# A router's eight columns appended to an expert pair's matmuls

## The chip, the cores and the metric

The kernel runs on one core of one Trainium2 chip. Its engines are TensorE (PE, with its weight loads as PEld), VectorE (DVE), ScalarE (ACT), GpSimd (POOL) and SyncE (SP, which issues the DMAs). The metric is the device time of one execution in microseconds, the median of several runs. Lower is better.

## The reference

The input is 32 audio clips of 40,000 samples. Each becomes 250 tokens of 192 features through a mel front end, and then passes four residual blocks: an attention block, a top-2 mixture of 8 experts, a second attention block, and a routed two-layer block. The change touches only the mixture of experts:

```python
x = layernorm(h)
scores = einsum('bsh,eh->bse', x, router_w) + router_b        # 8 router columns
probs = softmax(scores)
top_probs, expert_ids = top_k(probs, 2)
y = einsum('bsh,edh->bsed', x, expert_w) + expert_b           # 8 experts of 192 columns
w = top_probs / (sum(top_probs) + 1e-9)
h = h + sum over the two chosen experts of w * y
```

All 8 experts are computed for every token; the weights of the six that are not chosen are zero.

## The kernel before

**Steps and stages.** The work on a clip is cut into stages A, L, B, C, X, N, D, E and O, which run in different steps of a software pipeline: step j works on stage A and L of clip j, on B of clip j-1, on C (the router and its top-2) and X (the experts) of clip j-2, on N of clip j-3, on D (second attention) of clip j-4, on E (routed block) of clip j-5 and on O (output) of clip j-6. There are 38 steps. Steps 0 to 7 and 32 to 37 are written out; steps 8 to 31 run in a loop whose body holds two steps, so it has 11 back edges.

**Order.** Every engine has its own queue, whose order is written by hand in the function `step` of that engine. An engine works strictly down its queue, and semaphores link the queues. Nothing is planned at run time.

**Tokens and passes.** A clip's 250 tokens are two halves of 125, called t = 0 and 1. Float32 products are made from float16 parts in five matmul passes (`passes`, L745): the activations as a high part and a low part (`y1_s`, plus `y1_g` with the bias rows), the weights as a high and a low part. `token_major` (L755) makes the five matmuls of one half with the tokens as the stationary operand and the weights as the moving columns.

**Around the router, on PE (L801 to L963).** In a step PE makes the transposes of `xn`, `y0` and `y1`, the output matmuls of stage O, the front end's matmuls, the ten matmuls of q and k (L884), then the router: ten matmuls of 8 columns (five for each half, L894) into `bank_c`. Next come the transposes of `y3` for stage E (L902, after `ve_out`), expert groups 0 and 1 (L904, one pair of experts, 384 columns, one half each, into `bank_x0` and `bank_x1`), the mix of stage B (L910), the scores of stage D (L921, after `ve_qk`), the switch of stage E (ten matmuls of 8 columns, L931, after `ve_y3s`), the embedding (L941) and expert groups 2 and so on to 7. Group g works on half g % 2 of the experts' pair g // 2. A group from 2 on may overwrite its bank when the combine of the group two before it is done (`ve_combined`).

**Around the router, on DVE (L1108 to L1204).** DVE makes the low parts of `xn_s` and of `y1_s`, normalizes `y3`, makes the output rows (L1137, `ve_out`), the low part of the log mel rows (L1144), and then the top-2: two `max` over the router's 8 columns, `neg_top`, two `max_index`, `pick_hot` (L1148 to L1164). Then follow the low part `qk_tl` (L1168, `ve_qk`), six small operations from `denom` to `mix_w` (L1173 to L1192) which need ACT's exponentials of the top values, the low parts of `y3_s` (L1196, `ve_y3s`), and the first `combine` (L1204): h2 gets the outputs of two experts, each times its column of `mix_w`, for both halves. The other three combines come later in the step.

**Around the router, on ACT.** ACT copies `qk_th` from its bank (L592), makes the two exponentials of the top-2 (L597, after `ve_top`), then copies `y3_s` and `y3_g` (L602, L603), and then works on stage N.

**Banks.** There are eight PSUM banks of 512 float32 columns. `bank_c` holds the transposes of `y1`, then the router's 16 columns, then the hidden units of stage E, for which PE waits until `max_index` has read the router's columns (`ve_pick`, L978).

Of the kernel before, what the change touches and what calls it, by code (L numbers as in the profile page):

```python
# [41 lines left out]
ALU = mybir.AluOpType  # L42
ACT = mybir.ActivationFunctionType
F32 = mybir.dt.float32
F16 = mybir.dt.float16
# [5 lines left out]
TOKENS = 1 + (AUDIO - FRAME) // HOP  # L51
T = TOKENS // 2
BINS = FRAME // 2 + 1
MEL, MFCC = 40, 13
C = 192
CH = C // 2
QUERIES = 64
EXPERTS = 8
# [15 lines left out]
EXPERT_SCALE = 64.0  # L74
# [4 lines left out]
VALUE_SCALE = 64.0  # L79
EMBED_SCALE = 64.0  # L80
PAIR = 2 * C

STAGES = {"A": 0, "L": 0, "B": 1, "C": 2, "X": 2, "N": 3, "D": 4, "E": 5, "O": 6}
LAST = STAGES["O"]
# [4 lines left out]
def tower(nc, x, dft, ident, iota, mel_w, dct_w, embed_w, attn_w, router_w, expert_w, wq, wk, wv,  # L89
# [4 lines left out]
    with ExitStack() as ctx:  # L94
        def sb(name, shape, dt=F32):
            return ctx.enter_context(nc.sbuf_tensor(name, shape, dt))
# [4 lines left out]
        def sem(name):  # L101
            return ctx.enter_context(nc.semaphore(name))
# [13 lines left out]


        router_f = sb("router_f", [128, 2, EXPERTS])
        router_h = sb("router_h", [128, 4, EXPERTS], F16)
        expert_f = sb("expert_f", [128, 2, EXPERTS * C])  # L120
        expert_h = sb("expert_h", [128, 4, EXPERTS * C], F16)
        w1_f = sb("w1_f", [128, 2, EXPERTS * HID])
        w1_h = sb("w1_h", [128, 4, EXPERTS * HID], F16)
        wv_f = sb("wv_f", [128, 2, C])
# [40 lines left out]
        h1 = [sb(f"h1_{i}", [T, 2, C]) for i in range(2)]  # L165
# [4 lines left out]
        y1_s = [sb(f"y1_s{i}", [128, 3, TOKENS], F16) for i in range(2)]  # L170
        y1_g = [sb(f"y1_g{i}", [128, TOKENS], F16) for i in range(2)]
        top = sb("top", [T, 2, 8])
# [11 lines left out]
        h2 = [sb(f"h2_{i}", [T, 2, C]) for i in range(2)]  # L184
# [15 lines left out]
        qk_th = sb("qk_th", [128, 2, TOKENS], F16)  # L200
        qk_tl = sb("qk_tl", [128, 2, TOKENS], F16)
# [34 lines left out]
        bank_c = ps("bank_c", [128, 512])  # L236
        bank_d = ps("bank_d", [128, 512])
        bank_d2 = ps("bank_d2", [128, 512])
        bank_e = ps("bank_e", [128, 512])
        bank_x = [ps(f"bank_x{i}", [128, 512]) for i in range(2)]  # L240

        def halves(bank, rows, n):

            return bank[0:rows, 0:2 * n].rearrange("p (t n) -> p t n", t=2)
# [4 lines left out]
        s_split = sem("s_split")  # L249
# [5 lines left out]

        pe_frames, pe_dft, pe_mel, pe_embed = (sem(n) for n in ("pe_frames", "pe_dft", "pe_mel", "pe_embed"))
        pe_y0t, pe_scores_b, pe_mix_b, pe_proj_b = (sem(n) for n in ("pe_y0t", "pe_scores_b", "pe_mix_b", "pe_proj_b"))
        pe_y1t, pe_router, pe_expert = (sem(n) for n in ("pe_y1t", "pe_router", "pe_expert"))
        pe_clip, pe_y2t, pe_qk, pe_values, pe_scores_d, pe_probs_t, pe_mix_d = (
            sem(n) for n in ("pe_clip", "pe_y2t", "pe_qk", "pe_values", "pe_scores_d", "pe_probs_t", "pe_mix_d"))  # L260
        pe_y3t, pe_switch, pe_hot_t, pe_hidden, pe_out = (
# [4 lines left out]
        ac_y2, ac_xn, ac_xnt, ac_qk, ac_values, ac_probs_d, ac_probs_t = (  # L266
            sem(n) for n in ("ac_y2", "ac_xn", "ac_xnt", "ac_qk", "ac_values", "ac_probs_d", "ac_probs_t"))
# [3 lines left out]
        ve_mix_b, ve_h1, ve_y1, ve_top, ve_pick, ve_weigh, ve_mix_w, ve_pair, ve_combined = (  # L271
            sem(n) for n in ("ve_mix_b", "ve_h1", "ve_y1", "ve_top", "ve_pick", "ve_weigh", "ve_mix_w",
                             "ve_pair", "ve_combined"))
# [6 lines left out]
        ve_own = sem("ve_own")  # L280
# [43 lines left out]
        def first(j, n):  # L324

            return isinstance(j, int) and j == n

        def weights(dst, src, bias=None):

            if bias is None:  # L330
# [16 lines left out]
        LOADED = {g: 16 * len(loads) for g, loads in LOADS.items()}  # L347


        SPLITS = {1: [(router_f, router_h, EXPERT_SCALE, True, "experts"),  # L350
                      (expert_f, expert_h, EXPERT_SCALE, True, "experts")],
                  2: [(wv_f, wv_h, VALUE_SCALE, False, "values"), (qk_f, qk_h, 1.0, False, "attention")],
                  3: [(switch_f, switch_h, 1.0, True, "attention"), (w1_f, w1_h, HIDDEN_SCALE, True, "switch")]}
        OUT_WEIGHTS = 3

        MADE = {"C": 1, "X": 2, "D": 4, "E": 7}


        @block.sync
# [363 lines left out]
        def _(pe):  # L723
# [31 lines left out]
            def token_major(out_ap, *operands):  # L755

                five = passes(*operands)
                for n, (a_, w_) in enumerate(five):
                    last = pe.matmul(out_ap, a_, w_, start=(n == 0), stop=(n == len(five) - 1))  # L759
                return last  # L760
# [8 lines left out]
            def half(t):  # L769
                return slice(t * T, (t + 1) * T)  # L770
# [17 lines left out]

            def experts(x_, xp, g):

                t, pair = g % 2, g // 2
                if isinstance(x_, int) and x_ == 0 and g == 0:

                    pe.wait_ge(s_split, MADE["X"])

                if g >= 2 or old(x_, 1):
                    pe.wait_ge(ve_combined, 8 * x_ + g - 1)
                token_major(bank_x[g % 2][0:T, 0:PAIR], y1_s[xp], y1_g[xp], expert_h,
                            slice(pair * PAIR, (pair + 1) * PAIR), half(t)).then_inc(pe_expert, 1)

            def step(j, par, clip):  # L801
                a, l, b, c, x_, n, d, e, o = (clip(s) for s in "ALBCXNDEO")
# [74 lines left out]
                if d is not None:  # L877
# [6 lines left out]
                        last = feature_major(halves(bank_d, 128, TOKENS)[:, m, :], xn_s, None, qk_h,  # L884
                                             slice(m * 128, (m + 1) * 128), slice(0, TOKENS))
                    last.then_inc(pe_qk, 1)
                if c is not None:

                    if first(j, STAGES["C"]):

                        pe.wait_ge(s_split, MADE["C"])
                    pe.wait_ge(ve_y1s, c + 1)
                    for t in range(2):
                        last = token_major(bank_c[0:T, t * EXPERTS:(t + 1) * EXPERTS], y1_s[cp], y1_g[cp],  # L894
                                           router_h, slice(0, EXPERTS), half(t))
                    last.then_inc(pe_router, 1)
                if e is not None:

                    pe.wait_ge(ve_y3, e + 1)
# [73 lines left out]
                if e is not None:  # L973


                    pe.wait_ge(ac_mask, e + 1)
                    if c is not None:
                        pe.wait_ge(ve_pick, c + 1)  # L978
                    for m in range(2):
                        u = m  # L980
                        last = feature_major(halves(bank_c, 128, TOKENS)[:, m, :], y3_s, y3_g, w1_h,
                                             slice(u * 128, (u + 1) * 128), slice(0, TOKENS))
                    last.then_inc(pe_hidden, 1)
# [51 lines left out]
        def _(dve):  # L1035
# [32 lines left out]
                                             rdev[k][:, t:t + 1], ALU.subtract, ALU.mult)  # L1068
                return last

            def combine(x_, xp, pair):

                so_far = h2[xp] if pair else h1[xp]
                done = 8 * x_ + 2 * pair
                if pair:

                    dve.wait_ge(ve_combined, done)
                for t in range(2):
                    dve.wait_ge(pe_expert, done + t + 1)
                    dve.scalar_tensor_tensor(h2[xp][:, t, :], bank_x[t][0:T, 0:C],  # L1080
                                             mix_w[xp][:, t, 2 * pair:2 * pair + 1], so_far[:, t, :],
                                             ALU.mult, ALU.add).then_inc(ve_pair, 1)
                for t in range(2):
                    dve.wait_ge(ve_pair, done + t + 1)
                    dve.scalar_tensor_tensor(h2[xp][:, t, :], bank_x[t][0:T, C:2 * C],  # L1085
                                             mix_w[xp][:, t, 2 * pair + 1:2 * pair + 2], h2[xp][:, t, :],
                                             ALU.mult, ALU.add).then_inc(ve_combined, 1)

            def step(j, par, clip):
# [51 lines left out]
                if a is not None:  # L1141

                    dve.wait_ge(ac_log, a + 1)
                    dve.tensor_tensor(log_s[LOW_MEL:KE, :], log_mel[:, :], log_s[0:MEL, :],  # L1144
                                      ALU.subtract).then_inc(ve_log, 1)
                if c is not None:

                    dve.wait_ge(pe_router, c + 1)  # L1148
                    settled(dve)
                    for t in range(2):  # L1150
                        dve.max(top[:, t, :], bank_c[0:T, t * EXPERTS:(t + 1) * EXPERTS]).then_inc(ve_own, 1)
                    dve.wait_ge(ve_own, own + 2)
                    dve.tensor_scalar(neg_top[:, :], top[:, :, 0], -1.0 / EXPERT_SCALE, None,
                                      ALU.mult).then_inc(ve_top, 1)
                    for t in range(2):
                        dve.max_index(top_at[:, t, :], top[:, t, :],
                                      bank_c[0:T, t * EXPERTS:(t + 1) * EXPERTS]).then_inc(ve_own, 1)
                    own = own + 4

                    dve.wait_ge(ve_own, own)  # L1160
                    dve.tensor_tensor(pick_hot[:, :, :, :],
                                      iota_sb[0:T, :].unsqueeze(1).unsqueeze(1).to_broadcast([T, 2, 2, EXPERTS]),
                                      top_at[:, :, 0:2].unsqueeze(3).to_broadcast([T, 2, 2, EXPERTS]),
                                      ALU.is_equal).then_inc(ve_pick, 1)  # L1164
                if d is not None:

                    dve.wait_ge(ac_qk, d + 1)
                    dve.tensor_tensor(qk_tl[:, :, :], halves(bank_d, 128, TOKENS), qk_th[:, :, :],  # L1168
                                      ALU.subtract).then_inc(ve_qk, 1)
                if c is not None:  # L1170

                    dve.wait_ge(ac_top_exp, 2 * c + 2)
# [218 lines left out]
```

## Time and profile before

| | |
|---|---|
| median of 3 runs | 948.31 us |
| lowest and highest run | 945.21 and 952.06 us |
| span of the profiled execution | 949.7 us |
| busy: PE, DVE, ACT, POOL | 93%, 75%, 65%, 33% of the span |
| mean granted TensorE clock | 0.942 of 2.4 GHz |

The span is the time from the first to the last instruction of the one execution that the profiler recorded, and stands for that execution's own time. An engine's busy share is a mean over the whole span. A matmul's length in the timelines runs from its start to a modelled end, so matmuls in a row overlap in the listing; the difference of two starts tells what one costs in a row. Behind a row, `[0.56 <-PE bank_c L759]` says that the engine had been idle for 0.56 us and which instruction released it.

### The profile page before, as it was taken

The page shows a single profiled execution, that of the slowest core. Times are in us where ns is not written, and L with a number is a line of the kernel's source. Part 1 is how long each engine was busy: PE and PEld are TensorE (multiplying, and loading weights), DVE is VectorE, ACT ScalarE, POOL GpSimd, SP SyncE. Part 2 cuts the span into 40 slices and gives each one's busy share as a digit, 9 for nine tenths or more (in the row PEclk, how much of TensorE's full clock was granted, in tenths as well). Part 3 has the DMA queues.
Part 4 walks back from the last instruction along what each step waited for, and adds up shares of the span by engine and source line. Part 5 has one row for each costly group of instructions (what it writes and reads, how often), then busy time and mean ns, then how long its engine had stood idle before and what let it go on. Part 6 is the DMA issues. An engine that isn't in the chain of part 4 may idle for free.

```text
span 949.7 us, 21124 instructions
## 1 busy us (share of the span) xinstructions
PE 882.5 (93%) x6420; PEld 699.9 (74%) x6420; DVE 710.5 (75%) x2743; ACT 615.6 (65%) x1572; POOL 310.4 (33%) x661
## 2 busy tenths in 40 slices
PE   5488999999999999999999999999999999999975
PEld 3266788888787878868787887878788787887763
DVE  1386888888687878868787887878788687889651
ACT  4545577777575767757576775767667575766763
POOL 2113333333233333323333332333333233333330
PEclk9987999999898999989899999999989898999995
DMA  3100000000000000000000000000000000000000
GB/s 107 45 6 6 1 13 7 10 13 14 14 13 14 13 1 13 12 14 13 14 13 1 13 12 14 13 14 13 3 11 12 14 13 14 8 9 10 9 9 17
DMA packets 19362, 13.32 MB, mean 14 GB/s; under 512 B 9224, under 2 KB 18816, under 8 KB 19274
## 3 DMA queue, kind: packets, MB, share of 16 engines
q1 hardware_dynamic: 19274, 12.47, 5.0%
q14 instruction: 72, 0.59, 0.2%
q8 instruction: 16, 0.26, 0.1%
HBM read 6.32 MB, written 6.14 MB: 13 GB/s over the span
## 4 chain that ended last, share of the span: by engine, by line
PE 73%; DVE 11%; issue 8%; DMA 3%; ACT 3%; SPq 1%; DVEq 1%; POOL 0%; POOLq 0%; ACTq 0%
PE bank_x L759 21%; PE bank_c L766 7%; PE bank_d L921 5%; PE bank_d L766 5%; PE bank_d L759 4%; DMA expert_f<-in_expert_w 3%; PE bank_b L989 2%; PE bank_b L910 2%; PE bank_c L759 2%; PE bank_e L759 2%; PE bank_d L997 2%; DVE stats L1054 2%; PE bank_b L868 2%; PE bank_e L850 2%; PE bank_a L943 1%
## 5 line engine op out<-in xcount | busy, mean ns | idle before, releaser
L759 PE MATMUL bank_x<-expert_h,y_s 128*125 128x384 f16 x1024 | 228.0, 348 | 2.3 <-DVE h L1085 2.1
L759 PEld LDWEIGHTS bank_x<-expert_h,y_s 128*125 128x125 f16 x1024 | 141.9, 146 | 31.8 <-DVE h L1085 3.8
L415 POOL TENSOR_SCALAR var_eps<-moments 125x2 f32<-125x2 f32 x128 | 28.7, 224 | 393.9 <-DVE moments L1061 267.5
L1080 DVE SCALAR_TENSOR_TENSOR h<-bank_x,mix_w,h 125x192 f32<-125x192 f32 x256 | 96.6, 409 | 4.0 <-PE bank_x L759 2.3
L419 POOL TENSOR_TENSOR rdev<-var_eps,minus_half 125x2 f32<-125x2 f32 x128 | 92.2, 720 | 10.7
L1085 DVE SCALAR_TENSOR_TENSOR h<-bank_x,mix_w,h 125x192 f32<-125x192 f32 x256 | 93.8, 408 | 0.0
L759 PE MATMUL bank_x<-expert_h,y_g 97*125 97x384 f16 x256 | 88.5, 346 | 0.0
L1054 DVE BATCH_NORM_STATS2 stats<-h 125x6 f32<-125x192 f32 x256 | 79.4, 352 | 8.2 <-ACT h L624 3.9
L766 PE MATMUL bank_c<-y_s,w_h 128*128 128x250 f16 x512 | 74.0, 273 | 5.0 <-ACT units_h L658 3.4
L766 PE MATMUL bank_d<-xn_s,qk_h 128*128 128x250 f16 (+1 forms) x320 | 55.5, 295 | 14.0 <-DVE xn_s L1048 14.0
L624 ACT ACTIVATE h<-bank_a 125x384 f32<-125x384 f32 x32 | 15.7, 491 | 72.8 <-PE bank_a L943 72.8
L766 PEld LDWEIGHTS bank_d<-xn_s,qk_h 128*128 128x128 f16 (+1 forms) x320 | 27.2, 101 | 48.5 <-issue 23.3
L766 PEld LDWEIGHTS bank_c<-y_s,w_h 128*128 128x128 f16 x512 | 50.2, 103 | 13.8 <-ACT units_h L658 4.3
L1067 DVE TENSOR_SCALAR y<-h,moments,rdev 125x192 f32<-125x192 f32 x128 | 48.9, 415 | 5.9 <-POOL rdev L419 3.5
L850 PE MATMUL bank_e<-w_h,units_h 128*125 128x192 f16 x256 | 50.4, 256 | 1.2 <-ACT units_h L685 1.2
L592 ACT ACTIVATE qk_th<-bank_d 128x500 f16<-128x500 f32 x32 | 18.8, 587 | 49.1 <-PE bank_d L766 49.1
L568 ACT ACTIVATE power<-bank_a 102x250 f32<-102x250 f32 x32 | 12.2, 380 | 56.2 <-PE bank_a L861 56.1
L851 PE MATMUL bank_e<-w_l,units_h 128*125 128x192 f16 x256 | 48.5, 249 | 0.0
L447 POOL COPY h<-h 125x384 f32<-125x384 f32 x32 | 18.1, 566 | 93.0 <-DVE out_sb L1137 85.1
L1061 DVE BATCH_NORM_AGGREGATE moments<-stats 125x2 f32<-125x6 f32 x256 | 33.1, 167 | 19.2 <-issue 2.4
L497 POOL TENSOR_TENSOR units_l<-units,units_h 128x500 f16<-128x500 f32 x32 | 36.4, 1136 | 28.7 <-ACT units_h L685 28.7
L759 PE MATMUL bank_d<-wv_h,xn_s 128*125 128x192 f16 (+1 forms) x320 | 45.3, 260 | 0.0
(223 smaller groups left out, 2457.1 us busy)
## 6 DMA issues: line engine op xcount, KB each, us to landing
out<-out_sb SPq DMA_DIRECT2D x32, 187.5 KB
frame_sb<-in_x SPq DMA_DIRECT2D x32, 97.7 KB
expert_f<-in_expert_w SPq DMA_DIRECT2D x1, 768.0 KB
expert_f<-in_expert_w SPq DMA_DIRECT2D x1, 582.0 KB
w_sb<-in_w SPq DMA_DIRECT2D x1, 384.0 KB
w_f<-in_w SPq DMA_DIRECT2D x1, 256.0 KB
w_f<-in_w SPq DMA_DIRECT2D x1, 210.0 KB
wv_f<-in_wv SPq DMA_DIRECT2D x1, 192.0 KB, 28.9
```

The source lines that it names most:

```text
L419: pool.tensor_tensor(rdev[k][:, :], var_eps[k][:, :], minus_half[0:T, :], ALU.pow).then_inc(po_rdev[k], 1)
L497: pool.tensor_tensor(units_l[:, 2:4, :], units[:, 2:4, :], units_h[:, 2:4, :], ALU.subtract).then_inc(po_units, 1)
L759: last = pe.matmul(out_ap, a_, w_, start=(n == 0), stop=(n == len(five) - 1))
L766: last = pe.matmul(out_ap, w_, a_, start=(n == 0), stop=(n == len(five) - 1))
L850: pe.matmul(out_ap, units_h[:, u, half(t)], w2_h[:, u, :], start=(u == 0), stop=False)
L851: pe.matmul(out_ap, units_h[:, u, half(t)], w2_l[:, u, :], start=False, stop=False)
L921: last = pe.matmul(halves(bank_d, T, TOKENS)[:, t, :], q_, k_, start=(i == 0), stop=(i == len(five) - 1))
L1054: dve.bn_stats(stats[k][:, t, :], src[:, t, :]).then_inc(ve_own, 1)
L1061: last = dve.bn_aggr(moments[k][:, t, :], stats[k][:, t, :])
L1067: last = dve.tensor_scalar(dst[:, t, 0:C], src[:, t, :], moments[k][:, t, 0:1], rdev[k][:, t:t + 1], ALU.subtract, ALU.mult)
L1080: dve.scalar_tensor_tensor(h2[xp][:, t, :], bank_x[t][0:T, 0:C], mix_w[xp][:, t, 2 * pair:2 * pair + 1], so_far[:, t, :], ALU.mult, ALU.ad ...
L1085: dve.scalar_tensor_tensor(h2[xp][:, t, :], bank_x[t][0:T, C:2 * C], mix_w[xp][:, t, 2 * pair + 1:2 * pair + 2], h2[xp][:, t, :], ALU.mult ...
```

## The change

- The weights of the router become the last 8 columns of the array of expert weights (`expert_h` grows from 1536 to 1544 columns); the scaling and the splits into parts are the same operations on slices of it.
- The pairs of experts are worked in the order 3, 0, 1, 2. In the first two groups (one for each half) the columns are those of pair 3 and the router's 8, 392 columns in one bank of 512.
- PE's ten router matmuls, the semaphore `pe_router`, and the wait of the hidden matmuls on `ve_pick` go away; the wait on `ve_y1s` moves to the first expert group.
- On DVE the top-2 waits for the second expert group (`pe_expert`, 8c + 2) and reads columns 384 to 391 of the two experts' banks. `qk_tl` is placed ahead of the top-2. The combines take the pairs in the new order.

```diff
+ROUTER = EXPERTS * C
+PAIRS = (3, 0, 1, 2)
...
-        router_h = sb("router_h", [128, 4, EXPERTS], F16)
         expert_f = sb("expert_f", [128, 2, EXPERTS * C])
-        expert_h = sb("expert_h", [128, 4, EXPERTS * C], F16)
+        expert_h = sb("expert_h", [128, 4, ROUTER + EXPERTS], F16)
+        router_p = expert_h[:, :, ROUTER:ROUTER + EXPERTS]
+        expert_p = expert_h[:, :, 0:ROUTER]
...
             def experts(x_, xp, g):
-                t, pair = g % 2, g // 2
+                t, pair = g % 2, PAIRS[g // 2]
+                cols = slice(pair * PAIR, (pair + 1) * PAIR + (EXPERTS if g < 2 else 0))
...
+                if g == 0:
+                    pe.wait_ge(ve_y1s, x_ + 1)
                 if g >= 2 or old(x_, 1):
                     pe.wait_ge(ve_combined, 8 * x_ + g - 1)
-                token_major(bank_x[g % 2][0:T, 0:PAIR], y1_s[xp], y1_g[xp], expert_h,
-                            slice(pair * PAIR, (pair + 1) * PAIR), half(t)).then_inc(pe_expert, 1)
+                token_major(bank_x[t][0:T, 0:cols.stop - cols.start], y1_s[xp], y1_g[xp], expert_h,
+                            cols, half(t)).then_inc(pe_expert, 1)
...
-                if c is not None:
-                    if first(j, STAGES["C"]):
-                        pe.wait_ge(s_split, MADE["C"])
-                    pe.wait_ge(ve_y1s, c + 1)
-                    for t in range(2):
-                        last = token_major(bank_c[0:T, t * EXPERTS:(t + 1) * EXPERTS], y1_s[cp], y1_g[cp],
-                                           router_h, slice(0, EXPERTS), half(t))
-                    last.then_inc(pe_router, 1)
...
                     pe.wait_ge(ac_mask, e + 1)
-                    if c is not None:
-                        pe.wait_ge(ve_pick, c + 1)
...
-            def combine(x_, xp, pair):
+            def combine(x_, xp, nth):
-                so_far = h2[xp] if pair else h1[xp]
-                done = 8 * x_ + 2 * pair
-                if pair:
+                so_far = h2[xp] if nth else h1[xp]
+                done = 8 * x_ + 2 * nth
+                pair = PAIRS[nth]
+                if nth:
...
+                if d is not None:
+                    dve.wait_ge(ac_qk, d + 1)
+                    dve.tensor_tensor(qk_tl[:, :, :], halves(bank_d, 128, TOKENS), qk_th[:, :, :],
+                                      ALU.subtract).then_inc(ve_qk, 1)
                 if c is not None:
-                    dve.wait_ge(pe_router, c + 1)
+                    dve.wait_ge(pe_expert, 8 * c + 2)
                     settled(dve)
                     for t in range(2):
-                        dve.max(top[:, t, :], bank_c[0:T, t * EXPERTS:(t + 1) * EXPERTS]).then_inc(ve_own, 1)
+                        dve.max(top[:, t, :], bank_x[t][0:T, PAIR:PAIR + EXPERTS]).then_inc(ve_own, 1)
...
                         dve.max_index(top_at[:, t, :], top[:, t, :],
-                                      bank_c[0:T, t * EXPERTS:(t + 1) * EXPERTS]).then_inc(ve_own, 1)
+                                      bank_x[t][0:T, PAIR:PAIR + EXPERTS]).then_inc(ve_own, 1)
...
-                if d is not None:
-                    dve.wait_ge(ac_qk, d + 1)
-                    dve.tensor_tensor(qk_tl[:, :, :], halves(bank_d, 128, TOKENS), qk_th[:, :, :],
-                                      ALU.subtract).then_inc(ve_qk, 1)
```

## Rows read from the trace of the kernel before

**Rows 1.** The page, span and part 1: busy us (share of the span) xinstructions.

```profile
span 949.7 us, 21124 instructions
...
PE 882.5 (93%) x6420; PEld 699.9 (74%) x6420; DVE 710.5 (75%) x2743; ACT 615.6 (65%) x1572; POOL 310.4 (33%) x661
```

**Rows 2.** The page, part 4: the chain that ended last, by engine.

```profile
PE 73%; DVE 11%; issue 8%; DMA 3%; ACT 3%; SPq 1%; DVEq 1%; POOL 0%; POOLq 0%; ACTq 0%
```

**Rows 3.** Timeline of PE, one step: start, length, line, operation, xcount, [idle before].

```profile
549.53 0.40 PE L759 MATMUL bank_c<-router_h,y_s 128*125 128x8 f16 x4
...
550.07 0.20 PE L759 MATMUL bank_c<-router_h,y_g 97*125 97x8 f16 x1
...
550.13 0.41 PE L775 MATMUL bank_e<-ident_sb,y 125*128 125x125 f32 x2
...
552.06 0.33 PE L759 MATMUL bank_x<-expert_h,y_g 97*125 97x384 f16 x1
...
552.23 0.82 PE L910 MATMUL bank_b<-y,probs_b 125*128 125x193 f32 x4
...
554.47 0.40 PE L759 MATMUL bank_e<-switch_h,y_s 128*125 128x8 f16 x4
```

**Rows 4.** Timeline of DVE in the same step.

```profile
550.38 0.25 DVE L1151 MAX8 top<-bank_c 125x8 f32<-125x8 f32 x2 [0.56 <-PE bank_c L759]
...
552.85 0.17 DVE L1191 TENSOR_TENSOR mix_w<-pick_mix 125x16 f32<-125x16 f32 x1
552.95 0.41 DVE L1047 TENSOR_TENSOR y_s<-bank_e,y_s 128x250 f16<-128x250 f32 x1
553.37 0.42 DVE L1048 TENSOR_TENSOR y_s<-bank_e,y_s 64x250 f16<-64x250 f32 x1
...
554.48 0.73 DVE L1085 SCALAR_TENSOR_TENSOR h<-bank_x,mix_w,h 125x192 f32<-125x192 f32 x2
```

**Rows 5.** Timeline of ACT in the same step.

```profile
552.02 0.38 ACT L603 ACTIVATE y_g<-bank_e 64x250 f16<-64x250 f32 x1
```

**Rows 6.** Timeline of DVE, an early step that has no attention work.

```profile
66.29 0.25 DVE L1151 MAX8 top<-bank_c 125x8 f32<-125x8 f32 x2 [0.53 <-PE bank_c L759]
...
68.51 0.17 DVE L1191 TENSOR_TENSOR mix_w<-pick_mix 125x16 f32<-125x16 f32 x1
```

**Rows 7.** Waits over the span: us in total, times, longest us.

```profile
DVE xn_s L1047 <- issue: 38.1, 11, 3.7
...
PE bank_d L766 <- DVE xn_s L1048: 14.0, 13, 1.5
...
PE bank_e L775 <- DVE out_sb L1137: 6.7, 9, 1.7
```

**Rows 8.** Timeline of DVE at the loop's back edge, first and last of 11.

```profile
240.88 0.42 DVE L1047 TENSOR_TENSOR xn_s<-bank_d,xn_s 128x250 f16<-128x250 f32 x1 [3.49 <-issue]
...
795.13 0.42 DVE L1047 TENSOR_TENSOR xn_s<-bank_d,xn_s 128x250 f16<-128x250 f32 x1 [3.42 <-issue]
```

**Rows 9.** Timeline of PE, two steps that begin at a back edge.

```profile
355.83 0.65 PE L775 MATMUL bank_e<-ident_sb,y 125*128 125x125 f32 x2 [0.78 <-DVE out_sb L1137]
...
526.51 0.33 PE L759 MATMUL bank_x<-expert_h,y_g 97*125 97x384 f16 x1
...
528.92 0.40 PE L759 MATMUL bank_e<-switch_h,y_s 128*125 128x8 f16 x4
```

**Rows 10.** Windows: us, busy of five engines, granted clock, DMA share, GB/s.

```profile
352.00:355.40 3.40, 2.23 (x20) 1.46 (x20) 3.05 (x10) 1.09 (x3) 0.00 (x0) 1.00 0.02 5
...
355.40:358.80 3.40, 2.97 (x11) 2.46 (x12) 3.13 (x16) 2.15 (x9) 1.58 (x2) 0.50 0.19 39
...
541.90:567.50 25.60, 25.60 (x203) 20.72 (x201) 21.70 (x86) 18.68 (x49) 9.47 (x20) 1.00 0.05 12
...
898.00:915.00 17.00, 14.63 (x124) 11.11 (x123) 9.75 (x42) 11.96 (x29) 4.97 (x9) 1.00 0.05 13
```

**Rows 11.** Timeline of PE near the end, in the last of those stretches.

```profile
903.11 0.60 PE L766 MATMUL bank_c<-y_s,w_h 128*128 128x250 f16 x4 [1.09 <-ACT units_h L658]
```

More of the change, by code:

```diff
@@ L257, in tower @@
         pe_y0t, pe_scores_b, pe_mix_b, pe_proj_b = (sem(n) for n in ("pe_y0t", "pe_scores_b", "pe_mix_b", "pe_proj_b"))
-        pe_y1t, pe_router, pe_expert = (sem(n) for n in ("pe_y1t", "pe_router", "pe_expert"))
+        pe_y1t, pe_expert = (sem(n) for n in ("pe_y1t", "pe_expert"))
         pe_clip, pe_y2t, pe_qk, pe_values, pe_scores_d, pe_probs_t, pe_mix_d = (
@@ L347, in tower @@
         LOADED = {g: 16 * len(loads) for g, loads in LOADS.items()}
-        SPLITS = {1: [(router_f, router_h, EXPERT_SCALE, True, "experts"),
-                      (expert_f, expert_h, EXPERT_SCALE, True, "experts")],
+        SPLITS = {1: [(router_f, router_p, EXPERT_SCALE, True, "experts"),
+                      (expert_f, expert_p, EXPERT_SCALE, True, "experts")],
                   2: [(wv_f, wv_h, VALUE_SCALE, False, "values"), (qk_f, qk_h, 1.0, False, "attention")],
@@ L354, in tower @@
         OUT_WEIGHTS = 3
-        MADE = {"C": 1, "X": 2, "D": 4, "E": 7}
+        MADE = {"X": 2, "D": 4, "E": 7}
         @block.sync
```

## The prediction

> **What bounds the kernel now.** I read the page first. TensorE (PE) is busy for 93% of a span of 949.7 us, the next engine, VectorE (DVE), for 75% [rows 1], and PE holds 73% of the chain that ended last [rows 2]. Such shares are means over unlike steps, so I went on to one step of the loop. In the stretch from 541.9 to 567.5 us PE is busy for 25.60 of 25.60 us at a granted clock of 1.00 [rows 10]: in a plain step nothing but PE sets the time, and a wait on PE of any length is paid in full. The waits show what else there is: 11 times DVE stands still for about 3.4 us with no releaser, and PE then waits for DVE's `xn_s`, up to 1.5 us [rows 7]. These are the loop's back edges; DVE's first and last such gap lie 554.25 us apart [rows 8], so a round of two steps takes 55.4 us. I read the rest from the timelines of PE, DVE and ScalarE (ACT) around the router, in a plain step and in steps behind a back edge.
>
> **What leaves PE.** The router's ten matmuls start at 549.53 and the transposes behind them at 550.13 [rows 3]: 0.60 us of PE per step, in 32 steps. They were PE's own time, so this is a gain wherever PE does not wait right behind them.
>
> **What PE gets.** Ten expert matmuls become 392 columns instead of 384. No row has that shape. One expert matmul takes 0.17 us start to start (552.06 to 552.23) [rows 3], and 8/384 of ten of these is 0.03 us. The bounds are nothing (if weight loads hide it) and the 0.60 us that ten matmuls of 8 columns cost now. I take 0.03, because the row of the same operand and loads is nearest. The pair order itself moves no work; the new wait for `ve_y1s` stands before experts 0 in place of the router's, and the dropped wait of the hidden matmuls on `ve_pick` had been over long before. DMAs, POOL and SP issue the same instructions in the same order.
>
> **What moves on DVE.** The top-2 now waits for the second expert group, and DVE is a queue in program order: behind that wait stand the weights `mix_w`, then the low parts of `y3_s`, then the first combine. `qk_tl` stood behind it too; the change puts it ahead, so the attention scores keep their input. The low parts of `y3_s` are not moved ahead, and PE's switch matmuls wait for them. That is the term that decides.
>
> Its length: from the start of the max to that of `mix_w` 2.22 us in a step where `qk_tl` does not stand between (66.29 to 68.51) [rows 6]. From the start of `mix_w` to the end of the low parts 0.94 us (552.85 to 553.79) [rows 4]. Together 3.16 us. ACT's copy of `y3` now queues behind the softmax of the top-2, but ends 2.02 us behind the max (550.38 to 552.40) [rows 4, 5], before the 2.32 us at which DVE asks for it, so it adds nothing; if it were late it would lengthen the same wait. The old max starts 0.11 us behind the end of the router's last matmul (550.27 to 550.38) [rows 3, 4], and I use that for the new release.
>
> **A plain step.** The second expert group ended at 552.39 (552.06 and 0.33) [rows 3]. Without 0.60 and with 0.03 it ends at 551.82; the max starts at 551.93, the low parts end at 555.09. The switch started at 554.47 [rows 3], and would want to start at 553.90. So PE has 2.08 us of other work (the mix and the scores) where DVE needs 3.27: PE waits 1.19 us, and the step becomes 555.09 − 554.47 = 0.62 us longer. With about 0.05 us from a DVE end to a matmul's start I take 0.67. There are 16 such steps: 10.7 us.
>
> Is a second thing late? The first combine starts with the low parts' end, 1.3 us later than now, and frees the bank of experts 2 at about 556.2 (554.89 is the end of its half now [rows 4]); PE, pushed back itself, asks at 556.6. No further wait.
>
> **The 11 steps behind a back edge.** Here PE often waits for `out_sb` in front of the `y3` transposes, 9 times over the span [rows 7], 0.78 us in the one shown [rows 9]. Where it does, the router's 0.60 us buys nothing. In the other shown, the experts end at 526.84 and the switch starts at 528.92 [rows 9]; with a gain of nothing the low parts come at 526.84 + 0.11 + 3.16 + 0.05 = 530.16, which is 1.24 us later than now, and with a gain of 0.60 it is 0.64 us. I take 1.0: 11 us.
>
> **The five steps at the ends** (clips 0 to 2 without switch, the last two with fewer matmuls between). Less PE work covers the same chain; the price lies between nothing and about 2 us each. I take 0.8, near the loop's own: 4 us.
>
> **TensorE's clock.** Behind an idle of PE of this size the rows show the lower level: after the wait for `xn_s` and a router of 8 columns the granted clock is 1.00 from 352.0 to 355.4 and 0.50 from 355.4 to 358.8 [rows 10], that is 1.2 instead of 2.4 GHz, and every one of the 11 back edges has such a stretch. But near the end PE stood for 1.09 us between dense matmuls [rows 11] and the clock stayed at 1.00 from 898 to 915 [rows 10]. The new wait lies between both: dense score matmuls ahead of it, then switch matmuls of 8 columns. I let half of the 27 steps with a switch in the middle of the work meet one such stretch; 3.4 us at half speed lose 1.7 us of work each: 23 us. The bounds are none (0) and all (46 us). The Trainium skill ("TensorE: Matmul & The Clock Gate", "Why this matters for your kernels") asks only that the engine is not left idle for several microseconds between bursts; by that rule a wait of 1.2 us would cost no clock and the sum would be 26 us instead of 49. The back edges here speak against it.
>
> **Sum.** 10.7 + 11 + 4 + 23 = 49 us slower. Against the profiled span of 949.7 us that is 998.7; the median of the runs shown, 948.3, is 1.4 us below that span and inside their scatter (945.2 to 952.1), so I say 998 us.
>
> **Rivals.**
> (1) The wait appears, the clock holds: 949.7 + 26 = 976 us. For it speaks the idle near the end, against it all 11 back edges. Chance 0.23. It is also what the page's rule gives.
> (2) Every one of the waits drops the clock: 949.7 + 26 + 46 = 1022 us. The step's length shifts the place of the wait from step to step, so I hold all less likely than half. Chance 0.16.
> (3) The other side: DVE's chain is covered, PE never waits at the switch, and only the router's removal counts: 27 × 0.57 = 15 us gained, 934 us. It decides at the 2.08 us of PE work between the experts and the switch: the chain from the experts' end to the low parts would have to be shorter than that, and its rows say 3.27. Chance 0.06.
> (4) The eight columns cost as much as the old router (0.60 us a step) or the wait is half covered, so that both nearly cancel or add: within 1% in the second case, about 1015 us in the first. Chance of the second 0.06; the first lies inside the range.
>
> **How the numbers follow.** The forecast has 0.49, its rivals above 0.23, 0.16, 0.06 and 0.06. The time is that of the forecast, 998. The range has to hold (1) and (2) with the scatter: the low end is 976 less 0.2 us of chain in 29 steps and the scatter, 966; the high end 1022 plus 4 for the edges, 1026. Left out are (3), (4) and the far ends, under 2 in 10. About 1% is what a measurement of this kernel tells from no change: slower by more has 0.49 + 0.23 + 0.16 = 0.88, within it 0.06, faster 0.06.
>
> **What would show it.** In the profile after: an idle of about 1.2 us before the switch matmuls, put down to DVE's low parts of `y3_s`, in nearly every step; no idle before the scores; the experts' first two groups about 0.03 us longer in sum; the max released by the second expert group; a plain step of about 26.2 us at clock 1.00, or some 27.9 with a stretch at 0.50 behind the wait; more than the present 11 loop rounds' worth of such stretches. A wait at experts 2 in place of the switch, or none at all, would make the step on DVE, the one that decides, wrong.

## The result, and the profile after

The changed kernel takes 1047.8 us (median of four runs, 1042.8 to 1060.3) where the kernel before, run beside it, takes 948.0 (945.2 to 952.1). The ratio is 1.101, with a 95% interval of 1.096 to 1.107. One of the four runs, 1060.3, fell in a slower state, so the ratio and the differences below go by the other three, whose median is 1045.5. The prediction had the direction and the wait; the size, +49 us, came out at +100, above the top of its range, mostly because of the clock.

The page of the changed kernel, span and parts 1 and 4:

```profile
span 1043.7 us, 20462 instructions
PE 925.4 (89%) x6100; PEld 716.4 (69%) x6100; DVE 714.0 (68%) x2743; ACT 616.4 (59%) x1572; POOL 309.6 (30%) x661
PE 63%; DVE 18%; issue 10%; ACT 4%; DMA 3%; DVEq 1%; SPq 1%; POOL 0%; ACTq 0%; POOLq 0%
```

PE has lost its 320 router matmuls [rows 1], and yet its busy time grew by 42.9 us. Its idle time (span less busy) grew from 67.2 to 118.3, by 51.1. With the router's 32 times 0.60 us, 19 us, taken from PE's work, the same work takes some 62 us longer, and of the new idle 32 us are more than the router gave back. So there are two losses: PE waits more, and it works more slowly, the second being the larger. The mean granted clock fell from 0.942 to 0.891.

The waits, in us in total, times and longest us, say where the idle time is:

```profile
DVE top L1152 <- PE bank_x L762: 50.5, 32, 3.2
PE bank_e L762 <- DVE y_s L1043: 36.4, 30, 1.9
...
DVE xn_s L1042 <- issue: 38.6, 11, 3.7
...
PE bank_e L778 <- DVE out_sb L1133: 19.0, 16, 1.7
...
PE bank_d L769 <- DVE xn_s L1043: 14.6, 13, 1.5
```

Each clip's top-2 waits for an expert bank (first line), and PE then waits for the low parts of `y3_s` before the switch, 30 times, 36.4 us (second line). The DVE gaps at the back edges and the wait for `xn_s` stay as they were [rows 7]; the wait for `out_sb` grew from 6.7 us in 9 cases to 19.0 in 16.

The chain of waits through one step (start, us, what) shows the predicted queue in order:

```profile
356.60 1.68 PE bank_x L762 x10
358.37 0.09 DVE top L1152
...
359.06 0.48 ACT top_exp L600 x3
...
360.36 0.20 DVE pick_mix L1183
360.68 0.17 DVE y_s L1042
361.10 0.43 DVE y_s L1043
361.57 0.74 PE bank_e L762 x10
```

From the max (358.37) to the low parts' end (361.10 + 0.43 = 361.53) it takes 3.16 us, as predicted from [rows 4, 6]. In PE's timeline the switch's wait is the same in three steps in a row:

```profile
361.57 0.39 PE L762 MATMUL bank_e<-switch_h,y_s 128*125 128x8 f16 x4 [1.16 <-DVE y_s L1043]
...
363.43 1.54 PE L762 MATMUL bank_x<-expert_h,y_s 128*125 128x384 f16 x4
...
376.28 0.81 PE L762 MATMUL bank_x<-expert_h,y_s 128*125 128x384 f16 x4
...
391.18 0.40 PE L778 MATMUL bank_e<-ident_sb,y 125*128 125x125 f32 x2 [1.46 <-DVE out_sb L1133]
...
396.78 0.40 PE L762 MATMUL bank_e<-switch_h,y_s 128*125 128x8 f16 x4 [1.16 <-DVE y_s L1043]
...
423.03 0.40 PE L762 MATMUL bank_e<-switch_h,y_s 128*125 128x8 f16 x4 [1.16 <-DVE y_s L1043]
```

But four expert matmuls take 1.54 us behind the first wait and 0.81 us thirteen microseconds later. The windows (us, then busy us of PE, PE loads, DVE, ACT and POOL, then the granted clock) show why:

```profile
326.60:361.50 34.90, 31.08 (x228) 24.45 (x228) 28.48 (x112) 21.93 (x60) 11.02 (x22) 1.00 0.07 17
362.50:376.00 13.50, 13.50 (x51) 9.52 (x52) 7.37 (x34) 5.93 (x14) 2.98 (x10) 0.50 0.00 0
376.10:387.00 10.90, 10.89 (x91) 9.26 (x89) 6.34 (x22) 7.53 (x19) 4.96 (x9) 1.00 0.01 2
388.10:423.00 34.90, 31.08 (x228) 24.46 (x228) 28.43 (x112) 21.98 (x60) 11.03 (x22) 1.00 0.07 17
```

In the second line the clock is at its lower level, 1.2 instead of 2.4 GHz, for 13.5 us, though PE shows as busy for all of it. A loop step with a switch wait and no such stretch runs 26.25 us from switch to switch (396.78 to 423.03). In each of the loop's twelve rounds one of the two switch waits has such a stretch behind it: of 10.2 us in the first, then five times of 13.7 and six times of 10.2, 61.44 us apart. These steps take 32.46 (with 13.7) and 30.84 us (with 10.2) from one clip's frame transposes to the next.

### The profile page after: what moved, and what is told of

Same layout as the page of the kernel before. It is cut to its first block, busy times and chain, and to the rows that moved or that the text cites. A ratio compares the mean times of both kernels' runs of the same rounds, so it can differ in the third digit from the quotient of the medians.

```text
span 1043.7 us, 20462 instructions
## 1 busy us (share of the span) xinstructions
PE 925.4 (89%) x6100; PEld 716.4 (69%) x6100; DVE 714.0 (68%) x2743; ACT 616.4 (59%) x1572; POOL 309.6 (30%) x661
## 4 chain that ended last, share of the span: by engine, by line
PE 63%; DVE 18%; issue 10%; ACT 4%; DMA 3%; DVEq 1%; SPq 1%; POOL 0%; ACTq 0%; POOLq 0%
PE bank_x L762 22%; PE bank_c L769 8%; PE bank_d L762 5%; DMA expert_f<-in_expert_w 3%; PE bank_d L769 3%; PE bank_b L984 3%; PE bank_e L762 2%; PE bank_d L992 2%; DVE y_s L1043 2%; PE bank_e L956 2%; ACT top_exp L600 2%; DVE stats L1049 2%; PE bank_a L940 1%; PE bank_a L967 1%; PE bank_e L857 1%
## 5 line engine op out<-in xcount | busy, mean ns | idle before, releaser
L762 PE MATMUL bank_x<-expert_h,y_s 128*125 128x384 f16 (+1 forms) x1024 | 246.7, 369 | 9.1 <-DVE h L1081 7.4
L762 PEld LDWEIGHTS bank_x<-expert_h,y_s 128*125 128x125 f16 x1024 | 150.6, 155 | 45.0 <-DVE h L1081 9.4
L762 PE MATMUL bank_x<-expert_h,y_g 97*125 97x384 f16 (+1 forms) x256 | 93.1, 364 | 0.0
L769 PE MATMUL bank_c<-y_s,w_h 128*128 128x250 f16 x512 | 86.2, 303 | 5.0 <-ACT units_h L661 3.4
L600 ACT ACTIVATE top_exp<-top,neg_top 125x8 f32<-125x8 f32 x64 | 18.7, 293 | 101.5 <-DVE neg_top L1154 101.5
L762 PE MATMUL bank_d<-wv_h,xn_s 128*125 128x192 f16 (+1 forms) x320 | 60.8, 322 | 0.0
L762 PEld LDWEIGHTS bank_d<-wv_h,xn_s 128*125 128x125 f16 (+1 forms) x320 | 44.3, 174 | 18.7 <-issue 10.1
L762 PE MATMUL bank_e<-switch_h,y_s 128*125 128x8 f16 x256 | 22.5, 204 | 36.4 <-DVE y_s L1043 36.4
L762 PEld LDWEIGHTS bank_e<-switch_h,y_s 128*125 128x125 f16 x256 | 19.8, 141 | 42.3 <-DVE y_s L1043 40.6
L762 PEld LDWEIGHTS bank_x<-expert_h,y_g 97*125 97x125 f16 x256 | 39.5, 154 | 10.5
```

Of the source, the lines that this page charges most:

```text
L600: act.activation(top_exp[:, t, :], top[:, t, :], ACT.Exp, bias=neg_top[:, t:t + 1], scale=1.0 / EXPERT_SCALE, accum_out=exp_sum[:, t:t + 1 ...
L769: last = pe.matmul(out_ap, w_, a_, start=(n == 0), stop=(n == len(five) - 1))
```

## The experiments

The theories: the new wait at the switch costs its own length and, behind it, the clock; or one of the other parts costs (the columns, the pair order, the embedding and experts behind the wait); or DVE's chain itself has become the bound. The added matmuls of E3, E5, E6 and E8 to E10 write into a bank that is overwritten before anyone reads it; they add work on PE and change no result. E5, E6, E9 and E10 add one wait of PE with them, for that bank to be free.

### E1: the low parts ahead of the top-2

```diff
+                if e is not None:
+                    dve.wait_ge(ac_y3g, e + 1)
+                    low_parts(bank_e, y3_s).then_inc(ve_y3s, 1)
                 if c is not None:
                     dve.wait_ge(pe_expert, 8 * c + 2)
...
```

They are taken from behind `mix_w`; ACT's two copies of `y3` move ahead of its exponentials likewise.

> Theory W (the low parts of y3_s queued behind the top-2 make PE wait about 1.2 us at the switch, and TensorE's clock falls behind that wait): with the low parts of y3_s ahead of the top-2 on DVE, and the copies of y3 ahead of the top-2's exponentials on ACT, no wait at the switch is left; the next limit is experts 2, which wait for the first combine: max + 2.39 us to the end of mix_w + about 1.1 us to the first bank freed = 3.5 us behind the experts, where PE has 3.56 us of other work, so 0 to 0.3 us of idle there. A plain step then takes 25.0 to 25.4 us instead of 26.25, the stretches at clock 0.50 go back to those behind the loop's back edges, and the time is 930 to 955 us. Rival X (the 392 column matmuls, or reading the top-2 out of the experts' banks, cost the time): stays above 1000 us.

Measured: 976.3 us, ratio to before 1.027 (1.020 to 1.033); above the 930 to 955 us that the first theory gave, and far below the rival's 1000. PE's timeline shows that the wait at the switch is gone and where others stand:

```profile
302.11 1.55 PE L769 MATMUL bank_d<-xn_s,qk_h 128*128 128x250 f16 x10 [1.57 <-DVE xn_s L1043]
...
305.14 0.65 PE L778 MATMUL bank_e<-ident_sb,y 125*128 125x125 f32 x2 [1.48 <-DVE out_sb L1133]
...
339.45 0.86 PE L762 MATMUL bank_x<-expert_h,y_s 128*125 128x384 f16 x4 [0.37 <-DVE h L1081]
```

The top-2 still comes after the experts, so the first combine is late, and experts 2 wait 0.37 us for their bank: over the span 16.1 us in 29 waits. A plain step is 25.45 us, 0.10 below the 25.55 of before and not the 0.57 less that the router's removal offered. Behind a back edge PE arrives earlier and waits longer, for `xn_s` (19.0 us in all) and `out_sb` (17.0 us): there DVE, with its gap of 3.4 us, sets the pace. So 1045.5 − 976.3 = 69 us of the change's price hang on the place of the low parts; 24 us (976.3 less the 951.9 of before) do not.

### E2: the wait alone

```diff
                     dve.wait_ge(pe_router, c + 1)
+                    dve.wait_ge(pe_expert, 8 * c + 2)
```

This is the kernel before, its router and its 384 columns kept, with `qk_tl` ahead of the top-2.

> The kernel before, with its own router matmuls and 384 columns, in which the top-2 waits for the second expert group as well (and the low part qk_tl stands ahead of it, as in the change). Theory W: the same wait at the switch in 29 steps, the router's 0.6 us not saved, the same slow stretches: 1045 to 1075 us. Rival X: about 950 us, since neither the shape nor the bank of the top-2 changes. Rival T (the clock falls because PE lost the router's matmuls, not because of the wait): the waits alone, about 975 us.

Measured: 1020.4 us, 1.071 (1.064 to 1.078): between the theories' numbers, a miss of the first. The wait at the switch is there, 1.16 us, and a plain step is 26.78 us, the change's 26.25 and about the router's 0.53. So neither the 392 columns nor the order is needed for the wait. But the clock behaves otherwise. PE's timeline, and the windows behind it:

```profile
362.36 0.40 PE L759 MATMUL bank_e<-switch_h,y_s 128*125 128x8 f16 x4 [1.16 <-DVE y_s L1048]
```

```profile
362.40:382.80 20.40, 19.16 (x152) 15.77 (x152) 15.53 (x59) 15.39 (x37) 8.07 (x18) 1.00 0.01 1
383.30:389.00 5.70, 5.70 (x29) 3.90 (x28) 3.24 (x9) 0.59 (x1) 1.59 (x2) 0.50 0.12 26
```

Behind the same wait before the same matmuls the clock holds. In nine rounds of the loop in a row, of 58.0 us each, it falls once a round, at the back edge, and behind neither of the two switch waits. In rounds ahead of these and behind them it does fall at the switch, at 242.9 and 826.6 us, for 10.2 us each. An idle of 1.16 us is thus enough for a fall at some times and not at others.

### E3: matmuls in the place of the idle

```diff
+                    if x_ is not None:
+                        for n_ in range(7):
+                            pe.matmul(bank_c[0:T, 0:PAIR], y1_s[xp][:, 0, half(0)],
+                                      expert_h[:, 0, 0:PAIR], start=True, stop=True)
                     pe.wait_ge(ve_y3s, e + 1)
```

> The changed kernel with seven more matmuls of 384 columns (about 1.15 us, into columns of bank_c that nobody reads) between the scores and the switch, so that PE is busy where it waited. Theory W: the switch starts when it does now, but the clock no longer falls there; what is left are the waits themselves: 970 to 995 us, a plain step still 26.2 us. Rival T and rival X: about 1045 us, since neither the router's removal nor the shape is touched. If the wait cost its whole price without the clock: also about 1045 us.

Measured: 977.1 us, 1.030 (1.021 to 1.039). The switch still starts when it did; only the idle ahead of it is gone. PE's timeline and the windows:

```profile
394.87 1.35 PE L928 MATMUL bank_c<-expert_h,y_s 128*125 128x384 f16 x7
396.10 0.40 PE L762 MATMUL bank_e<-switch_h,y_s 128*125 128x8 f16 x4
```

```profile
345.00:401.00 56.00, 53.29 (x401) 42.62 (x399) 44.59 (x174) 38.10 (x99) 19.12 (x40) 1.00 0.04 11
```

Every plain step is 26.24 us, give or take 0.01. So of the change's price 1045.5 − 977.1 = 68 us went with the idle. The fill itself frees nothing, since the switch still waits for the same low parts; that part is the clock. The stretches at the lower level say the same: they sum to 229 us in the changed kernel's trace and to 95 in E3's, and half of the difference is 67 us.

### E4: the columns and the order alone

```diff
-                t, pair = g % 2, g // 2
+                t, pair = g % 2, (3, 0, 1, 2)[g // 2]
+                more = EXPERTS if g < 2 else 0
...
-                token_major(bank_x[g % 2][0:T, 0:PAIR], y1_s[xp], y1_g[xp], expert_h,
+                token_major(bank_x[g % 2][0:T, 0:PAIR + more], y1_s[xp], y1_g[xp], expert_h,
```

The kernel before, with its own router; nobody reads the 8 columns.

> The kernel before with the pair order and the eight extra columns of the change (392 columns in the first two groups), whose results nobody reads: the router's own matmuls into bank_c stay. Theory W: 0.03 us a step, about 1 us: 947 to 953 us. Rival X: a good part of the 100 us, above 1000 us.

Measured: 952.4 us against 951.9, ratio 1.0005 (0.9975 to 1.0035). A plain step grew from 25.55 to 25.59 us, 0.034 to 0.037 by the unrounded starts of two instructions. Taking the 0.03 was right; the upper bound of 0.60 is out.

### E5 and E6: the kernel before, with the back edge's idle filled

```diff
+                    if not isinstance(j, int) and par == 0:
+                        pe.wait_ge(ve_combined, 8 * x_)
+                        for n_ in range(7):
+                            pe.matmul(bank_x[0][0:T, 0:PAIR], y1_s[1 - xp][:, 0, half(0)],
+                                      expert_h[:, 0, 0:PAIR], start=True, stop=True)
                     pe.wait_ge(ve_xnt, d + 1)
```

These stand ahead of the q and k matmuls in the loop's first step. E6 has five more of them ahead of the transposes of `y3`, where PE waits for `out_sb`.

> The kernel before, with seven more matmuls of 384 columns (1.15 us, into an expert bank that is free there) ahead of the matmuls of q and k in the first step of each loop round, where PE waits 1.2 us for DVE's xn_s behind the back edge. Theory W (an idle of about 1.2 us among thin work costs the clock, and the low clock costs more than the idle): the stretches at 0.50 behind the 11 back edges go, their wait stays; a round falls from 55.4 to 52.5 to 53.5 us, the time to 920 to 935 us. Rival B (the low clock at the back edges follows something else there, such as DVE's own gap, and PE's idle is no cause): 950 to 965 us.

> As the run with the back edge filled, and five more such matmuls (0.82 us) ahead of the transposes of y3 in the same step, where PE then waits for out_sb. Theory W: if that second idle (0.8 to 1.4 us) alone still drops the clock in some rounds, this run is faster than the run with one fill by up to 10 us; if the one fill is enough, it is the same or up to 5 us slower, since the matmuls outlast the wait in some rounds. Rival B: 955 to 975 us.

Measured: E5 933.1 us, 0.978 (0.975 to 0.982); E6 930.7 us, 0.9765 (0.974 to 0.979), the fastest of all. E6's page and the window of its loop:

```profile
span 929.4 us, 21424 instructions
PE 881.2 (95%) x6564; PEld 699.1 (75%) x6564; DVE 708.9 (76%) x2743; ACT 615.8 (66%) x1572; POOL 310.4 (33%) x661
```

```profile
95.00:878.00 783.00, 778.78 (x6029) 626.15 (x6027) 644.26 (x2507) 544.35 (x1403) 278.62 (x586) 1.00 0.04 11
```

From 95 to 878 us the clock is at its upper level throughout. PE runs 144 matmuls more than before [rows 1] in 1.3 us less busy time. The kernel before thus lost 952.2 − 930.7 = 21.5 us to the clock behind its back edges, and not to the length of DVE's gaps, which stand in E6 too (38.7 us).

### E7: dense matmuls directly behind the embedding

```diff
                     experts(x_, xp, 2)
+                    experts(x_, xp, 3)
```

The changed kernel, with group 3 taken from its place behind the values.

> The changed kernel with expert group 3 directly behind group 2, so that twenty expert matmuls of 384 columns follow the embedding, where now come the values, the transposes of hot and the two-column matmuls of the clip statistics. Theory L (how long the clock stays low depends on how dense the work behind the wait is): the stretches of 10.2 and 13.7 us at 0.50 shorten to 3.4 or 6.8 us, and the time falls to 1000 to 1030 us, with the same 1.16 us at the switch. Rival F (the length is fixed, or set by where in the round the wait falls): stretches as now, 1040 to 1060 us.

Measured: 1015.4 us, 1.066 (1.063 to 1.069), inside the range of theory L. The same wait at the switch in two rounds, and the windows of the stretches behind it:

```profile
299.35 0.40 PE L762 MATMUL bank_e<-switch_h,y_s 128*125 128x8 f16 x4 [1.15 <-DVE y_s L1042]
...
363.92 0.40 PE L762 MATMUL bank_e<-switch_h,y_s 128*125 128x8 f16 x4 [1.16 <-DVE y_s L1042]
...
371.15 0.60 PE L769 MATMUL bank_c<-y_s,w_h 128*128 128x250 f16 x4 [0.33 <-ACT y_g L646]
```

```profile
300.30:313.70 13.40, 13.40 (x51) 9.36 (x52) 7.11 (x34) 5.78 (x13) 2.87 (x10) 0.50 0.00 0
365.40:368.50 3.10, 3.10 (x11) 2.18 (x12) 2.82 (x17) 1.39 (x5) 0.00 (x0) 0.51 0.00 0
368.70:388.90 20.20, 17.71 (x139) 14.11 (x137) 13.20 (x45) 13.59 (x29) 8.07 (x18) 1.00 0.01 2
```

At 365.0 us the clock falls as it did at 362.5 in the changed kernel, but with ten matmuls of 384 columns behind it instead of five it is back after 3.4 us, not 13.7. At 300.2 it falls behind the same wait, with the same ten matmuls behind it, and stays low for 13.7 us. In all, five of the loop's 24 switch waits have a stretch behind them, of 3.4 to 13.7 us, where the changed kernel has twelve of 10.2 or 13.7; the last 18 of the 24 have none. So the time went down as theory L said, but not by its mechanism alone: most falls at the switch did not come at all, and denser matmuls behind a fall did not always shorten it. Nor does the run isolate them: a wait of 0.33 us for the mask's copy has come in, the step is longer, and the falls come at other places (25 stretches in the whole trace, where the changed kernel has 29).

### E8: four of the seven matmuls

E3 with `range(4)`, which leaves 0.36 us of idle.

> The changed kernel with four in place of seven extra matmuls of 384 columns ahead of the switch, so that an idle of about 0.5 us is left there. Theory W: if the size of the idle decides, 0.5 us (the size of the waits for out_sb that alone did not drop the clock near the end of the run) costs no clock: 970 to 995 us, as with seven. Rival S (any idle at this place drops the clock): 1020 to 1050 us.

Measured: 986.5 us, 1.038 (1.034 to 1.041), as the first theory had it. PE's timeline:

```profile
341.79 0.39 PE L762 MATMUL bank_e<-switch_h,y_s 128*125 128x8 f16 x4 [0.36 <-DVE y_s L1047]
```

The wait is 11.0 us in all, in 25 waits, and nearly every plain step is 26.24 us: here an idle of 0.36 us mostly costs no clock. The 9 us more than in E3 go with the back edges: ten of the eleven have a stretch at the lower level behind them, seven in E3.

### E9 and E10: both remedies together

E9 is E1, and E10 is E3, with the added matmuls of E6 at the back edge.

> The change with the low parts of y3_s ahead of the top-2 (no wait at the switch), and with PE kept busy behind the back edges by the same twelve extra matmuls per round as in the kernel before with both fills (930.7 us). What is left of the change is the router's 0.6 us less about 0.37 us of wait at experts 2 and 0.03 us of columns: a plain step is 25.45 us instead of 25.55. Theory W: within 10 us of 930.7, 925 to 940 us, since the steps behind a back edge are paced by DVE's gap and gain nothing, and the last two steps wait longer at experts 2. Rival Y (the router's removal, once no wait follows, is worth its 0.6 us a step): 910 to 920 us.

> The changed kernel with all three fills: seven matmuls ahead of the switch, and the twelve behind the back edges. The clock then stays up as in the kernel before with both fills (930.7 us), so the difference to that one is the price of the change without the clock. Theory W: 16 plain steps at 0.69 us, 11 at 0.7 to 1.3 us, five steps at the ends some 4 to 9 us: 25 to 35 us more, 955 to 966 us. Rival P (the waits cost more than their length even at full clock, through later waits on other engines): over 975 us.

Measured: E9 960.5 us, 1.012 (1.007 to 1.018), which neither theory had; E10 961.5 us, 1.011 (1.006 to 1.015), as expected. Every second round of E9 has a fall left, behind the 0.37 us for which experts 2 wait. PE's timeline and the windows of one:

```profile
449.95 1.54 PE L762 MATMUL bank_x<-expert_h,y_s 128*125 128x384 f16 x4 [0.37 <-DVE h L1090]
```

```profile
450.20:453.30 3.10, 3.10 (x14) 2.26 (x13) 2.88 (x17) 1.01 (x4) 0.00 (x0) 0.50 0.00 0
453.80:470.00 16.20, 16.20 (x129) 13.69 (x130) 10.63 (x37) 12.96 (x28) 8.05 (x18) 1.00 0.01 2
```

E10's window shows no fall at all between 95 and 937 us:

```profile
95.00:937.00 842.00, 823.55 (x6140) 653.88 (x6138) 667.02 (x2575) 566.99 (x1453) 286.04 (x599) 1.00 0.04 11
```

E10 and E6 are thus the changed kernel and the one before with the clock taken out in the middle of the work: 961.5 − 930.7 = 31 us is what the change costs in waits (the ratios to the kernel before, 1.0107 and 0.9765, give 32). The rest is the clock: 1045.5 − 961.5 = 84 us lost after, less the 21.5 lost before, gives about 62. The page said the same by other numbers: 32 and 62.

## Why the prediction had the sign and not the size

**The columns and the router.** 0.03 us per step was taken and about 0.035 measured (E4).

**DVE's chain and PE's wait.** 3.16 us was predicted and 3.16 measured; the wait at the switch came out at 1.16 us, not 1.19, and the plain step at 26.24 to 26.25 us, not 25.55 + 0.67 = 26.22. No further wait was foreseen at experts 2 and none came in the plain step; it came in E1, where the switch no longer held PE back.

**The sum of the waits.** 26 us was predicted, 31 measured (E10 less E6). The steps behind a back edge were put between a gain of nothing and of 0.60 us from the router. PE now waits for `out_sb` 16 times instead of 9, 1.46 us at 391.18 where the step shown of before had 0.78 [rows 9]: the difference, 0.68, is what the router gave back and a little more. That points to the lower end of the step's gain. The switches' starts in E10 and E6 say where the waits lie: of the 29.8 us between the two spans, 15 plain steps hold 10.4, the 11 steps behind a back edge 12.6 (1.14 each, where 1.0 was taken), and the two ends 6.8 (where 4 was taken).

**The clock: the step that failed.** The term let half of 27 steps meet a stretch of 3.4 us, which loses 1.7 us at half speed: 23 us, with 46 as the bound if all did. About 62 came. The number of stretches was nearly right, in part by luck: the traces have 29 at the lower level after and 15 before, 14 more, where 13.5 were let fall; but 17 stand behind a switch wait (twelve of the loop's 24, so half was right there), five back edges have lost theirs, and two more came at the ends. The length was wrong: the 17 last 10.0 us in the mean. All stretches at the lower level sum to 229 us after and 112 before; the 117 us more, at half speed, are 59 us. A loop step with a stretch of 13.7 us lost 32.46 − 26.24 = 6.2 us, one of 10.2 us lost 4.6, not 1.7. So the step that failed is the price of one stretch.

The error could have been seen in the trace of before. The stretch read there, 3.4 us long [rows 10], is one of only three of that length among the loop's eleven; the other eight are of 6.8 us. One of them, in a window of the kernel before:

```profile
410.10:416.80 6.70, 5.95 (x21) 5.07 (x22) 5.89 (x24) 3.65 (x14) 1.57 (x2) 0.50 0.18 44
```

One example was taken for the size, and it was the shortest. The row also showed what to doubt: PE was busy for 2.97 of its 3.40 us, so the clock stays low while PE works, and the idle ahead does not tell for how long. Rival (2), all steps with 3.4 us each, stopped at 1022 us for the same reason.

**Rival (1), and the rule.** The clock holds: 976 us. E3, where the idle is filled so that the clock does hold at the switch, took 977.1, so its sum was good and its condition false. The sum's fit is in part luck: the waits cost 31 us and not 26, and E3's trace has 17 us less at the lower level than that of the kernel before. The Trainium skill ("TensorE: Matmul & The Clock Gate", "Why this matters for your kernels") asks that PE is not left idle for several microseconds between bursts of matmuls. By that rule 1.16 us costs no clock. The trace disagrees: all twelve rounds of the loop had a stretch of 10.2 or 13.7 us behind such a wait, and 0.37 us was followed by one in every second round of E9.

**Rival (3)** fell with the wait in 30 steps; **rival (4)** with E4, which has the columns at about 0.035 us, and with the wait of 1.16 us, which is not half covered.

**Open.** What makes a wait at the switch cost the clock in one of two steps of a round and not in the other, nor in E2's nine rounds, is not settled; within a kernel it recurs at a fixed distance, 61.44 us after and 58.0 in E2, which are those kernels' rounds. What sets a stretch's length is open too. In the changed kernel the same matmuls follow the stretches of 13.7 and of 10.2 us; in the eleven rounds from the second on, the long ones begin about 0.8 us behind the switch's start and the short ones 0.4 to 0.6. E7 had 3.4 and 13.7 us with the same denser matmuls behind. E9's span is 26.5 us above E6's, 13.6 of them between the loop's first and last switch and 13 at the ends, where two falls come early and the last two steps with experts wait 1.18 and 1.85 us at experts 2; what each of these costs was not separated.

## What to carry to other kernels

On the engine that bounds a kernel, a new wait costs its length and whatever the clock does behind it, which here was twice as much; read the length of every low-clock stretch in the trace before pricing one, and do not take one example for all. Before a wait is moved up a queue that is worked in program order, list what stands behind it and who waits for that: here the low parts of `y3_s`, which have nothing to do with the router, decided. Where an idle of PE can't be removed, a few matmuls that nobody reads can be cheaper than the idle: twelve per round took the kernel before from 952.2 to 930.7 us.

## What the runs showed of the hardware

- The clock can stay at its lower level while PE is busy without a pause: 13.50 us of 13.50, and longer (13.7 us) than any idle near it (1.16 us).
- The idle's length alone does not decide. 0.37 us among small matmuls (8 switch columns and the embedding ahead, E9) was followed by the lower level in every second round; 0.36 us directly at the switch (E8) mostly not; 1.16 us in E2's nine rounds never.
- How long the clock stays low follows neither from the wait ahead nor from the matmuls behind alone: behind waits of 1.16 us and with the same matmuls behind, 10.2 us seven times and 13.7 five times in the changed kernel's loop; with the denser matmuls of E7, 3.4 us at 365.0 and 13.7 at 300.2.
